# Attention of a fused graph and mixture-of-experts layer: additions by head, a product moved to ScalarE, steps and consumers apart

**Trace summary.** The page is one execution under the profiler, slowest core; times in us unless marked ns, Lnnn a source line. Parts: engine busy times, 40 slices in busy tenths (PEclk is TensorE's granted clock), DMA queues, the critical chain, the costliest instruction groups (busy, mean ns, idle before and its releaser), DMA issues.

```text
span 1326.4 us, 16942 instructions
## 1 busy us (share of the span) xinstructions
PE 1111.8 (84%) x5488; PEld 608.3 (46%) x5489; DVE 849.7 (64%) x1403; ACT 465.7 (35%) x1027; POOL 683.2 (52%) x330
## 2 busy tenths in 40 slices
PE   6998978989687778878879889888987996888892
PEld 4543433434343334434434434443433334888882
DVE  8666875877576775776785787577746504544444
ACT  3200000000433333434434534443555661444451
POOL 7388874758042625446445447335654862334341
PEclk9998989989688778889889889888988998889996
DMA  5576657755310101101000100300000001312115
GB/s 214 202 271 260 230 192 269 253 175 186 120 36 19 51 0 44 27 3 55 12 7 28 36 5 13 127 1 11 7 1 1 18 1 45 118 52 56 54 51 204
DMA packets 45367, 114.49 MB, mean 86 GB/s; under 512 B 8886, under 2 KB 26334, under 8 KB 36574
## 3 DMA queue, kind: packets, MB, share of 16 engines
q1 hardware_dynamic: 39789, 102.41, 23.3%
q0 software_dynamic: 4352, 9.05, 2.0%
q10 hardware_dynamic: 1152, 2.10, 0.4%
HBM read 90.79 MB, written 14.32 MB: 79 GB/s over the span
## 4 chain that ended last, share of the span: by engine, by line
PE 52%; DVE 14%; issue 4%; ACT 3%; POOL 3%; DMA 2%; SPq 1%; ACTq 0%; POOLq 0%
PE ps L1409 9%; PE ps L1366 9%; PE ps L1502 9%; PE ps L1565 6%; DVE mx L1127 5%; PE ps L1385 4%; PE ps L1293 4%; PE ps L1584 3%; PE ps L1576 2%; POOL pb L666 1%; DVE rd L1110 1%; DVE cmp L1012 1%; DVE yT L1115 1%; ACT pb L764 1%; PE ps L1442 1%
## 5 line engine op out<-in xcount | busy, mean ns | idle before, releaser
L666 POOL TENSOR_TENSOR pb<-pb 128x2048 f32<-128x2048 f32 (+1 forms) x70 | 289.3, 4134 | 301.6 <-PE ps L1366 238.0
L1127 DVE TENSOR_REDUCE mx<-ps 128x1 f32<-128x512 f32 (+3 forms) x576 | 338.1, 636 | 158.5 <-PE ps L1409 126.0
L764 ACT ACTIVATE pb<-ps 128x512 f32<-128x512 f32 (+2 forms) x576 | 291.2, 564 | 382.2 <-PE ps L1502 307.1
L1409 PE MATMUL ps<-kst,qst 96*128 96x512 f32 (+3 forms) x576 | 252.5, 479 | 72.1 <-DVE mx L1127 64.0
L1502 PE MATMUL ps<-qst,kst 97*128 97x512 f32 (+2 forms) x576 | 232.8, 450 | 32.6 <-DMA qst<-mrow 19.3
L1293 PE MATMUL ps<-ring,gs 128*128 128x512 f32 x512 | 241.0, 610 | 9.7 <-issue 4.9
L1409 PEld LDWEIGHTS ps<-kst,qst 96*128 96x128 f32 x576 | 111.2, 205 | 220.6 <-DVE mx L1127 102.5
L649 POOL TENSOR_TENSOR acc_p<-acc_p,ring 128x1024 f32<-128x1024 f32 x80 | 200.5, 2507 | 21.3 <-DMA ring<-adj_t 13.0
L1502 PEld LDWEIGHTS ps<-qst,kst 97*128 97x128 f32 x576 | 115.3, 207 | 104.2 <-ACT pb L764 59.5
L1366 PE MATMUL ps<-pb,v 128*32 128x512 f32 (+3 forms) x1152 | 161.9, 638 | 0.0
L1293 PEld LDWEIGHTS ps<-ring,gs 128*128 128x128 f32 x512 | 96.9, 196 | 108.9 <-issue 101.7
(11 more groups left out here) (192 smaller groups left out, 1283.0 us busy)
## 6 DMA issues: line engine op xcount, KB each, us to landing
ring<-adj_t SPq DMA_DIRECT2D x64, 1024.0 KB, 4.9
qst<-hl SPq DMA_DIRECT2D x96, 64.0 KB, 2.0
pb<-dispatched_rows SPq DMA_DIRECT2D x72, 66.0 KB, 1.9
kst<-result_rows SPq DMA_DIRECT2D x8, 512.0 KB, 7.3
kst<-hl SPq DMA_DIRECT2D x48, 64.0 KB, 2.0
w<-w_t SPq DMA_DIRECT2D x1, 2728.0 KB, 9.6
cs<-cos_t SPq DMA_DIRECT2D x8, 256.0 KB, 3.3
cs<-sin_t SPq DMA_DIRECT2D x8, 256.0 KB, 3.9
```

The source lines that it names most:

```text
L666: nc.gpsimd.tensor_tensor(pb[:, even % PB, :, lo:CH], pb[:, even % PB, :, lo:CH], pb[:, odd % PB, :, lo:CH], ALU.add).then_inc(s_add, 1)
L764: nc.scalar.activation(pb[:, sn % PB, h, lo:CH], ps[:, n % SB, lo:CH], ACT.Exp, scale=SCALE).then_inc(s_exp, 1)
L1127: nc.vector.reduce_max(mx[:, TPC * h + t, k:k + 1], bank[:, 0:w], X_AXIS).then_inc(free(o), 1)
L1409: last = nc.tensor.matmul(bank[:, 0:w], qst[0:STACK, c % QS, h, P * t:P * t + P], kst[0:STACK, h // 2, CH * k:CH * k + w], start=True, sto ...
```

**Timings so far.**

| what | value |
| --- | --- |
| time, median of 3 runs | 1331.16 us (1320.86 to 1331.57) |
| time of the profiled execution | 1328.25 us, its span 1326.4 us, mean granted clock 0.901 |
| busy over the span | PE 84%, DVE 64%, POOL 52%, ACT 35% |
| attention, PE busy in 330-450, 450-600, 600-750, 750-900, 900-1010, 1010-1100 us | 91.8, 120.8, 129.3, 127.9, 97.0, 80.2 us |
| granted clock in the same stretches | 0.80, 0.82, 0.89, 0.91, 0.90, 1.00 |
| GpSimd's addition of a pair, four heads of 512, alone | 4.57 us |
| VectorE: product of the normalised rows, 330-1110 us | x8, 14.2 us, mean 1.77 us |
| VectorE: shifted router logits, 32 elements wide, 330-1110 us | x8, 13.0 us, mean 1.63 us (a product as wide took 0.18 us) |
| VectorE idle before the sum of the projection, and before the sum of squares, 330-1050 us | 9.4 us (for PE), 6.6 us of 6.7 (for ACT) |
| the same comparison of ranks as below in two neighbouring instructions of its shape | 0.42 us each |

**Computes.**

```python
x = x + gnn(layernorm(x), adj)            # adj @ (features @ W.T) / deg, then a linear layer
u = layernorm(x)
# attention: 4 heads, 2 key heads, head size 32, causal over T = 4096
h = rmsnorm(u, ln1_w)
q, k, v = h @ wq.T, h @ wk.T, h @ wv.T    # rotary embedding on q and k
att = softmax(where(causal, q @ k.T / sqrt(32), -1e30))
u = u + (att @ v) @ wo.T
# routing and experts
flat = rmsnorm(u, ln2_w)
probs = softmax(flat @ router_w.T)        # 8 experts
tp, ti = top_k(probs, 2); tp = tp / (sum(tp) + 1e-9)
out = sum over the 2 experts e of tp[e] * ((silu(flat @ w1[e].T) * (flat @ w3[e].T)) @ w2[e].T)
x = x + u + out
```

**Patch.**

- GpSimd adds a pair of steps in four instructions, one per head; each waits for its own head's exponential only, and the denominators wait for all four.
- The product that writes the normalised rows into `pay` is made by ScalarE, four `Copy` activations with a scale, in place of one VectorE `tensor_tensor`.
- The steps after the attention are put at other places (`AFTER_AT`, `AFTER_STRETCH`), squares (`sq`), root (`fa`) and routing (`rs`) get places of their own, and a step may lie in the next chunk. The reader of a TensorE product (`wa`, `fy`, `rl`, `cs`) is an entry of its own, put in when the next of the listed steps or maxima comes up, or at the end of the step.
- The maxima are spread over a smaller share of chunks 1 to 6, and chunk 3 also issues two dispatches per step.

The diff, without the declaration of the semaphore `s_inv`:

```diff
--- before.py
+++ after.py
@@ -26,14 +26,15 @@
 
 
 
-SPREAD = [0.85, 0.9, 0.9, 0.92, 0.93, 0.94, 0.94, 0.9]
+SPREAD = [0.85, 0.8, 0.85, 0.88, 0.9, 0.91, 0.92, 0.9]
 
 PROJ_AT, PROJ_GAP = 2, 2
 
-AFTER_AT = {"r0": 2.3, "r1": 2.6, "r2": 2.9, "r3": 3.2, "yd": 3.4, "wo": 3.8, "sum": 4.2, "fn": 4.8, "ft": 5.6,
-            "rt": 6.0, "rx": 6.3, "rf": 7.2, "cu": 7.7}
+AFTER_AT = {"r0": 2.2, "r1": 2.5, "r2": 2.8, "r3": 3.1, "yd": 3.4, "wo": 3.8, "sq": 4.2, "sum": 4.8, "fa": 5.0,
+            "fn": 5.6, "ft": 6.2, "rt": 6.6, "rx": 7.0, "rs": 7.4, "rf": 8.4, "cu": 8.8}
+CONSUMER = {"wo": "wa", "ft": "fy", "rt": "rl", "cu": "cs"}
 MAXIMA_LAG = 2.0
-AFTER_STRETCH = {1: 1.0, 2: 1.3}
+AFTER_STRETCH = {1: 1.0, 2: 1.1}
 SCORE_COST, MASK_COST, VALUES_COST, DEN_COST = 0.24, 0.12, 1.0, 0.45
 
 RING = 4
@@ -45,7 +46,7 @@
 QS = 3
 PB = 6
 DIRECT = {0: (0,), 7: (15,)}
-DISPATCHES = {2: 2}
+DISPATCHES = {2: 2, 3: 2}
 SB = 3
 IB = 3
 SCALE = 1.0 / float(np.sqrt(np.float32(HD)))
...
@@ -342,7 +344,7 @@
 
         NORM = ("n1", "n2", "n3", "n4", "hrow")
         DIVIDE = ("r0", "r1", "r2", "r3", "yd")
-        AFTER = DIVIDE + ("wo", "sum", "fn", "ft", "rt", "rx", "rf", "cu")
+        AFTER = DIVIDE + ("wo", "sq", "sum", "fa", "fn", "ft", "rt", "rx", "rs", "rf", "cu")
         PROJECT = ("qa", "qb", "v", "kk")
 
         def items_of(c):
@@ -369,7 +371,7 @@
 
         def after_at(c):
 
-            return [2 + (AFTER_AT[k] - 2) * AFTER_STRETCH.get(c, 1.5) for k in AFTER]
+            return [2 + (AFTER_AT[k] - 2) * AFTER_STRETCH.get(c, 1.3) for k in AFTER]
 
         EARLY = {2: 4, 3: 12, 4: 12, 5: 12, 6: 12}
         n_early = sum(EARLY.values())
@@ -393,7 +395,7 @@
             lo = max(0, P * (key - TPC * c))
             return SCORE_COST * (CH - lo) / CH + MASK_COST * (key >= TPC * c)
 
-        waiting = []
+        waiting, turns, pending = [], [], []
         for c in range(NCH):
             its = items_of(c)
             n_keys = TPC * (c + 1)
@@ -401,49 +403,65 @@
             due = [SPREAD[c] * total * n / len(its) for n in range(len(its))]
             if its[-1][0] == "mt":
                 due[-1] = due[-2] + MAXIMA_LAG
-            turns = list(zip(after_at(c), AFTER)) if c else []
+            if c:
+                turns += [(steps_before(c) + at, k, c - 1) for at, k in zip(after_at(c), AFTER)]
             now = 0.0
+
+            def consume():
+                if pending:
+                    kind, d = pending.pop()
+                    ORDER.append((kind, d))
+                    if kind == "cs":
+                        waiting.extend(("dispatch", d, n) for n in range(2 * TPC))
 
             def emit_due(done_keys):
                 while due and due[0] <= now:
                     due.pop(0)
                     ORDER.append(its.pop(0))
+                    consume()
                 while turns and turns[0][0] <= done_keys:
-                    ORDER.append((turns.pop(0)[1], c - 1))
-                    if ORDER[-1][0] == "cu":
-                        waiting.extend(("dispatch", c - 1, n) for n in range(2 * TPC))
+                    consume()
+                    _, kind, d = turns.pop(0)
+                    ORDER.append((kind, d))
+                    if kind in CONSUMER:
+                        pending.append((CONSUMER[kind], d))
 
             for key in range(n_keys):
                 sn = steps_before(c) + key
                 for h in range(NH):
                     ORDER.append(("score", sn, h))
                     now += cost(c, key)
-                    emit_due(key + 0.2 * (h + 1))
+                    emit_due(sn + 0.2 * (h + 1))
                 if sn:
                     ORDER.append(("values", sn - 1))
                     if key == 0:
                         ORDER.append(("evacuate", c - 1))
                     now += VALUES_COST
                 if sn % 2 and (sn - 1) // 2 not in direct:
-                    ORDER.append(("add", (sn - 1) // 2))
+                    ORDER += [("add", (sn - 1) // 2, h) for h in range(NH)]
                 if sn % 2 == 0 and sn >= 4:
                     m = (sn - 4) // 2
                     ORDER.append(("den", m))
                     if key == 2:
                         ORDER.append(("evden", c - 1))
                     now += DEN_COST
-                emit_due(key + 1)
+                emit_due(sn + 1)
+                consume()
                 for _ in range(DISPATCHES.get(c, 1)):
                     if waiting:
                         ORDER.append(waiting.pop(0))
             ORDER += its
-            assert not turns
+        assert not turns
         ORDER += waiting
         ORDER += [("values", N_STEPS - 1), ("evacuate", NCH - 1)]
         ORDER += [("den", N_PAIRS - 2), ("den", N_PAIRS - 1), ("evden", NCH - 1)]
-        ORDER += [(k, NCH - 1) for k in AFTER]
+        for k in AFTER:
+            ORDER.append((k, NCH - 1))
+            if k in CONSUMER:
+                ORDER.append((CONSUMER[k], NCH - 1))
         ORDER += [("dispatch", NCH - 1, n) for n in range(2 * TPC)]
-        NO_BANK = ("score", "values", "add", "den", "evacuate", "evden", "dispatch", "sum", "fn", "rx", "rf", "mr",
+        NO_BANK = ("score", "values", "add", "den", "evacuate", "evden", "dispatch", "wa", "sq", "sum", "fa",
+                   "fn", "fy", "rl", "rx", "rs", "rf", "cs", "mr",
                    "weights") + NORM[:4] + DIVIDE
         ITEM, ITEMS_BEFORE = {}, {}
         for o in first_items[:n_early] + ORDER:
@@ -661,10 +679,12 @@
                 if kind == "add":
                     even, odd = 2 * c, 2 * c + 1
                     lo = first_column(odd)
-                    pool.wait_ge(s_exp, NH * (odd + 1))
-                    pool.wait_ge(s_pv, even + 1)
-                    nc.gpsimd.tensor_tensor(pb[:, even % PB, :, lo:CH], pb[:, even % PB, :, lo:CH],
-                                            pb[:, odd % PB, :, lo:CH], ALU.add).then_inc(s_add, 1)
+                    h = o[2]
+                    pool.wait_ge(s_exp, NH * odd + h + 1)
+                    if h == 0:
+                        pool.wait_ge(s_pv, even + 1)
+                    nc.gpsimd.tensor_tensor(pb[:, even % PB, h, lo:CH], pb[:, even % PB, h, lo:CH],
+                                            pb[:, odd % PB, h, lo:CH], ALU.add).then_inc(s_add, 1)
                 if kind == "dispatch":
                     t, r = o[2] // 2, o[2] % 2
                     if o[2] == 0:
@@ -785,23 +805,32 @@
                 elif o[0] == "hrow":
                     act.wait_ge(s_item, ITEM[o] + 1)
                     nc.scalar.activation(hT[:, N - CH:N], item_bank(o), ACT.Copy, scale=ln1s[:, 0:1]).then_inc(free(o), 1)
-                elif o[0] == "sum":
+                elif o[0] == "sq":
                     c = o[1]
                     await_read(act, ("wo", c))
                     nc.scalar.activation(sqa[:, :, :], us[:, TPC * c:TPC * c + TPC, :], ACT.Square).then_inc(s_sqa, 1)
-                elif o[0] == "fn":
+                elif o[0] == "fa":
                     act.wait_ge(s_ss, o[1] + 1)
                     nc.scalar.activation(sta[:, 1, :], sta[:, 0, :], ACT.Sqrt, bias=eps6[:, 0:1],
                                          scale=1.0 / C).then_inc(s_sd, 1)
-                elif o[0] == "ft":
-                    act.wait_ge(s_item, ITEM[o] + 1)
-                    nc.scalar.activation(yT[:, :], item_bank(o), ACT.Copy, scale=ln2s[:, 0:1]).then_inc(free(o), 1)
+                elif o[0] == "fn":
+                    c = o[1]
+                    act.wait_ge(s_inv, c + 1)
+                    if c:
+                        act.wait_ge(s_disp, 16 * 2 * TPC * c)
+                    for t in range(TPC):
+                        nc.scalar.activation(pay[:, 0, t, 0:C], us[:, TPC * c + t, :], ACT.Copy,
+                                             scale=sta[:, 2, t:t + 1]).then_inc(s_fn, 1)
+                elif o[0] == "fy":
+                    turned = ("ft", o[1])
+                    act.wait_ge(s_item, ITEM[turned] + 1)
+                    nc.scalar.activation(yT[:, :], item_bank(turned), ACT.Copy,
+                                         scale=ln2s[:, 0:1]).then_inc(free(turned), 1)
                 elif o[0] == "rx":
                     c = o[1]
                     act.wait_ge(s_rm, c + 1)
                     nc.scalar.activation(lg[:, :, :], lg[:, :, :], ACT.Exp).then_inc(s_re, 1)
-                    if c:
-                        act.wait_ge(s_disp, 16 * 2 * TPC * c)
+                    act.wait_ge(s_fn, TPC * (c + 1))
                     nc.scalar.copy(pay[:, 1, :, 0:C], pay[:, 0, :, 0:C]).then_inc(s_cp, 1)
 
             def step(i, k, scale=True, gate=True, turned=True):
@@ -1059,7 +1088,8 @@
             def item(o):
                 nonlocal routing
                 kind, c = o[0], o[1]
-                if kind in ("score", "values", "add", "den", "evacuate", "evden", "dispatch"):
```

(19 more changed lines are left out.)

**Outcome.** The kernel now needs 2.4% less time.

The kernel after takes 1295.62 us (median of 4 runs, 1289.85 to 1301.96) against 1328.01 us for the kernel before beside it: a ratio of 0.9756, 95% interval 0.9713 to 0.9799. That is 32 us, some 2.4%, less. The profiled execution took 1294.25 us (before 1328.25), with a span of 1292.4 us and a mean granted clock of 0.912 (before 0.901).

A forecast was written before the change was run, and what follows sets the result against it. In the attention, in-order TensorE, busy 80 to 90%, was taken to wait mainly for VectorE, held by GpSimd. 1331 - 30 - 8 + 3 = 1296 us, a little less with a higher clock: forecast 1294 us, range 1260 to 1322.

The forecast's parts named there:

- GpSimd's additions hold VectorE's instructions: In the attention, VectorE instructions wait out GpSimd's additions: a rank comparison took 4.18 us, its like 0.42 us.
- The holds shrink to a quarter, 28 us of VectorE saved: Additions a quarter as long hold VectorE's comparison, division and shifted logits a quarter as long: 28 of 37 us saved.
- Half of VectorE's 58 us lies on the path, 30 us: Shorter holds, the moved product and fewer waits free 58 us of VectorE; half counted as kernel time, 30 us.
- Earlier maxima save 8 of the 19.3 us of waits for their DMA: In the attention, earlier row maxima cut TensorE's 19.3 us of waits for the maxima's DMA by 8 us.
- Costs of 3 us, longer additions and four more instructions on ScalarE: Four additions take 5.4 us against 4.57, and ScalarE gets four instructions per chunk: 3 us, mostly in the last chunk.
- The way to a slower end: Denser maxima and longer, back-to-back additions delay denominators and exponential buffers, up to 0.5 us per pair: 1360 us; slower 0.06.
- A little less if the clock rises: Fuller work may raise the granted clock, then 0.80 to 0.91, putting the time a little under the summed 1296 us.

The follow-up runs named there:

- the order alone: Kernel after with additions joined again and the normalised product back on VectorE, leaving new step places, later readers and new maxima spread: 1311.11 us, ratio 0.987.

**Why the prediction was right in its time and wrong in its parts.**

The kernel went from 1328.01 to 1295.62 us (ratio 0.9756, 0.9713 to 0.9799) where 1294 us had been forecast. **The main cause is the one line that spreads the row maxima of the next chunk over 0.8 to 0.92 of a chunk instead of 0.9 to 0.94: alone on the kernel before it brought 20 us (ratio 0.9849, 0.9794 to 0.9904), and with the old line put back alone in the kernel after (1311.24 us, ratio 0.991) 16 to 20 us were lost. The second cause is GpSimd's additions by head: 10 us alone (0.9928, 0.989 to 0.9965), 14 us on top of the new spread (1311.34 to 1297.54 us).** The two together gave 0.9739 (0.9681 to 0.9798), the whole change. The forecast had the shares the other way round: 30 us from an unhindered VectorE, 8 us from the earlier maxima.

- *GpSimd's additions hold VectorE's instructions:* right. Before, a comparison of ranks (a step of the routing) of 0.42 us by itself took 4.18 us and ended 0.3 us after the 4.51 us addition that ran beside it. With four additions of 1.3 us the longest hold around 558 us was 1.1 us. Row maxima, which VectorE reads from PSUM, took 0.68 us in both kernels. The Trainium skill ("SBUF — State Buffer", section "Who interferes with whom") says that a VectorE instruction with two SBUF inputs contends with a GpSimd instruction that reads SBUF, and that the second blocks until the first is done; the comparison began 0.6 us after the addition, and its 4.18 us agree. Not every hold fits it: in the kernel with short additions alone a subtraction of 0.87 us, with both inputs in SBUF, began 0.4 us before the first of four additions and took 6.13 us.
- *The holds shrink to a quarter, 28 us of VectorE saved:* right in size for the three groups of instructions that it counted, too large for the engine. With the additions by head alone, comparison, division and shifted logits went from 48.0 to 20.4 us, 27.6 us less, but VectorE as a whole got back only 22.1 us. On the weights the cast fell from 17.1 to 6.0 us and the subtraction behind it rose from 7.0 to 19.4 us: the hold fell on the next instruction, and two subtractions of 0.87 us took 6.1 us, through four additions in a row.
- *Half of VectorE's 58 us lies on the path, 30 us:* this step failed, it is the term that was sized too large. The 58 us were 28 us of holds, the product of 14 us and 16 us of waits for other engines' results. Half of the holds, 14 us, is about what the additions by head brought: 10 us alone, with TensorE's waits for maxima and divided values shorter by 4.1 and 8.1 us, and 14 us beside the new spread. Of the other 30 us, counted as 15, nothing can be seen. The product of the normalised rows, moved to ScalarE, brought nothing: with it back on VectorE, where it took 7.0 us with the short additions, the kernel took 1292.4 us. Nor did readers set later than straight behind their products: with them straight behind again VectorE waited 4.7 us longer for the projection, but the kernel took 1293.4 us. And with the new spread and the additions alone, every step, reader and product as before, the ratio was 0.9739. VectorE's time counted only where TensorE waited for it; with the additions by head alone the engine was busy for 22 us less and the kernel 10 us shorter, so over half became idle time of VectorE.
- *Earlier maxima save 8 of the 19.3 us of waits for their DMA:* sized too small. The wait fell to 5.7 us with the new spread alone, 13.6 us less, and 6 us more went from the waits for maxima and divided values; in the two traces TensorE's whole idle time fell by 19.7 us, while its busy time was 5.6 us longer. The wait is the end of a chain: last maximum, its reduction, a product that turns it, VectorE's copy, a DMA, and only then the first score of the next chunk. TensorE works its list in order, so at a chunk end it stands until the chain is done. TensorE's first scores of chunks 2, 3 and 7 in the kernel before (start, duration, and in brackets the wait):

```profile
422.30 0.79 PE L1502 MATMUL ps<-qst,kst 97*128 97x512 f32 x1 [6.08 <-DMA qst<-mrow]
512.96 0.79 PE L1502 MATMUL ps<-qst,kst 97*128 97x512 f32 x1 [3.99 <-DMA qst<-mrow]
...
976.97 0.95 PE L1502 MATMUL ps<-qst,kst 97*128 97x512 f32 x3 [2.14 <-DMA qst<-mrow]
```

VectorE's copy for the last of them ended 3.6 us before that score began, and TensorE had other work for only part of that time:

```profile
973.14 0.28 DVE L1132 TENSOR_SCALAR mrow<-ps 16x128 fp32r<-16x128 f32 x1 [1.97 <-PE ps L1416]
```

In the kernel after the score of chunk 7 began at 941.88 us, again 3.6 us after the end of the copy (937.98 us, 0.28 us long), but TensorE worked on the steps of chunk 6 until then and did not wait. The chain did not get shorter, it began earlier. The first scores of chunks 2 and 3 in the kernel after:

```profile
420.02 0.79 PE L1530 MATMUL ps<-qst,kst 97*128 97x512 f32 x1 [1.13 <-DMA qst<-mrow]
497.54 0.79 PE L1530 MATMUL ps<-qst,kst 97*128 97x512 f32 x1 [2.22 <-DMA qst<-mrow]
```

- *Costs of 3 us, longer additions and four more instructions on ScalarE:* about right for what it named. GpSimd's additions of a pair grew from 4.57 to 5.2 us in the mean, and TensorE waited 2.1 us for them in all (0.4 before). With the product back on VectorE TensorE's wait for probabilities was 17.1 us, against 18.5 us with it on ScalarE. Left out was that this wait would grow with the order: from 10.4 us before to 17.1 us with the order alone, the product still on VectorE. With the new spread alone it was 12.7 us, so most of that goes with the new places of the steps.
- *The way to a slower end* (denser maxima and longer additions delay the denominators): did not happen in the time. The wait for maxima fell from 53.1 to 40.0 us. Its premise, additions back to back that hold VectorE as long as before, came true at two places of the kernel after, in the last chunk, where TensorE has no maxima to wait for.
- *A little less if the clock rises:* the granted clock of chunk 2, between the copies of the values, rose from 0.78 to 0.88, that of chunk 6 from 0.91 to 0.95, and TensorE's busy time in the two fell by 5.6 and 2.2 us for the same work. TensorE idled less in both (20.0 to 10.8 us, 16.9 to 10.5 us). Which of the two causes brought the clock is not shown: in chunk 2 it was 0.87 with the additions alone and 0.83 with the spread alone, in chunk 6 0.93 and 0.95, one execution each, and the mean clock of the kernel before alone ranged from 0.886 (1338.7 us) to 0.909 (1314.5 us).

Two errors of opposite sign, some 16 to 20 us too much for VectorE (30 against 10 to 14) and 12 us too little for the spread (8 against 20), nearly cancel; that the time came within 2 us of the forecast is in part luck. Left open is why chunk 2 gained most (90.9 to 76.2 us in the traces): with the additions alone it took 76.7 us, with the order alone 80.4 us, with the spread alone 85.8 us, with the spread and the additions 83.7 us, all in single profiled executions.

**What to carry to other kernels.**

Look first at the wait that ends in a chain over several engines and a DMA, and at the latest work that feeds it: to start that work earlier by a few per cent of the stage cost one line and gave more than the shorter additions (20 us against 10 when made alone, 16 to 20 against 13 to 14 when put back alone). Time taken off an engine counts only where another waits for it: of the 22 us that VectorE got back by shorter additions some 10 us reached the end, and of the product moved away nothing. When long instructions of GpSimd hold VectorE's, cut them into pieces, even if their sum is longer: the comparison of ranks fell from 2.36 to 0.72 us by this alone. But a piece's length is no bound of the hold, as the 5.44 us of a cast beside four pieces show; look in the trace for pieces that run in a row.

**What was not expected of the hardware.**

A hold is a matter of place. In the kernel after with long additions, the comparison of ranks took 0.42 us on the mean of eight, as by itself, and the shifted logits took 1.96 us. In the kernel with short additions alone, the cast of the weights lost 11 us of its time and the subtraction behind it gained 12 us. The sum over all of VectorE's instructions has to be read, not one line of it: it fell by 22.1 us where three lines fell by 27.6 us.

Pieces do not always let VectorE in. Two subtractions of the weights in the kernel with short additions alone (6.13 and 6.11 us, 0.87 us otherwise) and two casts in the kernel after (5.44 and 5.39 us, 0.50 us otherwise) lasted until four additions in a row were over. Each began 0.04 to 0.42 us before the first of them. In other places an instruction of VectorE that met a pair's additions was held by one of them only, as around 558 us. What decides between the two is not shown.

Four additions of 512 took 4.97 to 5.00 us in a row where one of 2048 took 4.57 us, so each instruction more cost GpSimd about 0.14 us.
